# A new order of steps in the five engine tables of an audio tower kernel

## Chip, cores and metric

One Trainium2 chip, all 8 cores, one program on each with its own part of the batch and no traffic between them. The metric is the device time of the slowest core in microseconds.

## The reference

The input is x, 32 sequences of 512 steps of 128 features. Each passes one tokenizer and two layers:

```
h = batchnorm(conv3(sign(x), sign(kernel)) + bias)                 # 510 x 64
h = h + sum over 8 heads: softmax(q k' / sqrt(64)) ln(h) VO        # q, k of 32 from ln(h)
h = h + top-1 mixture of 8 experts over gelu(ln(h) W1 + b1)        # 256 hidden
h = h + (relu(causal(q k')) / row number) v Wo                     # one head
h = h + top-2 mixture of 6 three-layer experts, ln(h) as input
```

## The kernel before

Each core has four sequences, b = 0 to 3, and holds everything in SBUF. The unit of work is a step, written name@b.k, and each engine has a table of its steps (PE_STEPS, DVE_STEPS, ACT_STEPS, POOL_STEPS, SP_STEPS) that a loop at the end of its block emits in exactly that order. Nothing is reordered when the kernel runs: an engine takes its steps one by one, and a step first waits for the semaphores of what it reads and of the buffers that it overwrites. So the tables are the schedule. What each step is and how it depends on others is in the functions and the same in both kernels.

The steps of a sequence, in order of dependence:

- x is turned to signs (DVE signs, L1074), transposed on PE (xq) and copied by ACT; conv on PE, batch norm on DVE (conv, L1081). The four x_in loads, one for a sequence, go out at the start with the weights; two of them are issued behind all weights (L561 to L572).
- Layer norm: moments, POOL's inverse root (root, L682), centre and parts on DVE, then xt on PE (a transposition) and ACT. There are four of these for each sequence, numbered 1 to 4.
- Attention of 8 heads: z projects (PE, two copies on ACT at L770 and L775, the low part z_low on POOL at L692). max (32 for each sequence) computes scores only for their maxima in two banks, m_bank, and DVE takes the maximum (L1098). For each pair of heads, k = 0 to 3, the maxima become a shift (DVE, PE, ACT) that SP moves by two DMAs into a row of z_all (L611), where the scores of that pair find it. Then scores (PE), exp (ACT, L800) and ctx (PE, L1457); four ctx and eight scores for each pair. context copies the pair's result out (ACT, L809); one of its rows holds the softmax sums.
- The sums go a long way, in sequences 0 to 2: SP's sums moves them to 32 rows (4 KB, L588), DVE's sums inverts them (L1113), SP's back moves them to two rows (L598), SP's spread broadcasts each to 64 partitions (two DMAs of 128 KB, L604), and POOL's scale multiplies (L709). In sequence 3, SP broadcasts first (L592), and DVE inverts and multiplies (L1116, L1118).
- vo (PE, 32 products) needs all four scaled pairs. Then hid, gate and y (first mixture; y adds on POOL, and for two blocks of sequence 3 on DVE), zl, vl, lg, av (second attention), rh, rl, route, e1, e2, o (second mixture) and store.

Results of PE other than scores, maxima and ctx go to three banks g_bank in turn, in the order of PE's table (BANK_STEPS); a step waits until the step three places ahead in that list has been read out.

The setup of the weights is a handful of DVE steps in the midst of the first sequence: weight_peaks, weight_scales, split_rows, split_mixture, split_weights, causal_scales. SP's rows moves what split_rows writes.

The step warm@0.n issues n products of 128x128 whose result nobody reads (L1325). It waits for nothing but the start.

```
            for what, b, k in steps_of(PE_STEPS):
                steps[what](b, k)
```

Of the kernel before, what the change touches and what calls it, by code (L numbers as in the profile page):

```python
# [95 lines left out]
max@0.23 scores@0.6 scores@0.7 ctx@0.2 turn_weight_peaks@0 scores@0.8 max@0.24 scores@0.9 max@0.25 shift@0.2
scores@0.10 max@0.26 scores@0.11 max@0.27 ctx@0.3 max@0.28 scores@0.12 max@0.29 ctx@0.4 scores@0.13 max@0.30
scores@0.14 ctx@0.5 scores@0.15 xt1@1 scores@0.16 max@0.31 scores@0.17 ctx@0.6 scores@0.18 z@1.0 shift@0.3 z@1.1
scores@0.19 ctx@0.7 max@1.0 spread_weights@0 scores@0.20 max@1.1 scores@0.21 max@1.2 z@1.2 scores@0.22 ctx@0.8
z@1.3 ctx@0.9 max@1.3 z@1.4 max@1.4 scores@0.23 max@1.5 scores@0.24 max@1.6 z@1.5 max@1.7 scores@0.25 max@1.8  # L100
# [6 lines left out]
scores@1.19 ctx@1.7 scores@1.20 xq@3 scores@1.21 shift@1.3 ctx@1.8 scores@1.22 xt1@2 scores@1.23 ctx@1.9 z@2.0  # L107
xt2@0 z@2.1 ctx@1.10 max@2.0 scores@1.24 max@2.1 scores@1.25 max@2.2 z@2.2 max@2.3 scores@1.26 max@2.4 scores@1.27
max@2.5 z@2.3 max@2.6 scores@1.28 max@2.7 scores@1.29 max@2.8 z@2.4 max@2.9 scores@1.30 max@2.10 scores@1.31
max@2.11 z@2.5 max@2.12 ctx@1.11 max@2.13 shift@2.0 max@2.14 z@2.6 hid@0 max@2.15 max@2.16 z@2.7 ctx@1.12 max@2.17  # L110
scores@2.0 max@2.18 scores@2.1 max@2.19 ctx@1.13 max@2.20 ctx@1.14 shift@2.1 max@2.21 scores@2.2 max@2.22 ctx@1.15
scores@2.3 gate@0 scores@2.4 max@2.23 scores@2.5 max@2.24 y@0.0 max@2.25 scores@2.6 max@2.26 scores@2.7 max@2.27
y@0.1 scores@2.8 shift@2.2 scores@2.9 max@2.28 y@0.2 max@2.29 y@0.3 max@2.30 ctx@2.0 max@2.31 ctx@2.1 scores@2.10
shift@2.3 scores@2.11 ctx@2.2 scores@2.12 ctx@2.3 scores@2.13 vo@1 scores@2.14 conv@3 scores@2.15 ctx@2.4
scores@2.16 xt3@0 scores@2.17 ctx@2.5 scores@2.18 zl@0 scores@2.19 vl@0 scores@2.20 ctx@2.6 scores@2.21 ctx@2.7
scores@2.22 xt2@1 scores@2.23 xt1@3 scores@2.24 hid@1 scores@2.25 z@3.0 ctx@2.8 ctx@2.9 ctx@2.10 ctx@2.11 z@3.1
scores@2.26 lg@0.0 max@3.0 lg@0.1 scores@2.27 max@3.1 ctx@2.12 scores@2.28 z@3.2 lg@0.2 scores@2.29 max@3.2 z@3.3
max@3.3 scores@2.30 max@3.4 lg@0.3 scores@2.31 max@3.5 z@3.4 max@3.6 gate@1 z@3.5 max@3.7 y@1.0 max@3.8 y@1.1
shift@3.0 max@3.9 ctx@2.13 z@3.6 max@3.10 y@1.2 max@3.11 y@1.3 max@3.12 av@0 max@3.13 scores@3.0 max@3.14
scores@3.1 ctx@2.14 max@3.15 z@3.7 max@3.16 scores@3.2 shift@3.1 max@3.17 scores@3.3 max@3.18 ctx@2.15 max@3.19  # L120
# [1538 lines left out]
```

## Time and profile before

| | us |
|---|---|
| median of 3 runs | 397.48 (396.85 to 399.16) |
| profiled execution, span of its slowest core (6) | 395.3 |
| median less that span | 2.2 |
| spans of the eight cores | 392.2 to 395.3 |
| busy: PE, DVE, ACT, POOL | 338.8, 242.7, 179.8, 123.3 |
| mean granted clock of PE, core 6 | 0.914 |

The span runs from the first to the last instruction of a core. Rows give a time from the span's start, then a duration in us; a group gives its count, its busy time in us, the mean of one in ns, and the idle time of the engine before its instructions, with what ended it. The step to which an instruction belongs follows from counting the table through.

### The profile page before, as it was taken

How to read it: one execution, taken by the hardware profiler on the slowest of the kernel's cores; microseconds unless marked ns; L12 is line 12 of the kernel's file. 1: busy time of each engine (PE TensorE's matmuls, PEld its weight loads, DVE VectorE, ACT ScalarE, POOL GpSimd, SP SyncE). 2: the span in 40 equal slices, each digit the busy share in tenths (PEclk: the TensorE clock that was granted, in tenths of full speed). 3: DMA queues.
4: the chain of work that ended last, by engine and by line, in shares of the span. 5: the costliest groups of instructions: out<-in, count | busy, mean ns of one | idle time of the engine just before them, and what ended most of it. 6: DMA issues, size and time to landing. Idle time of an engine off the chain costs nothing.

```text
span 395.3 us, 5445 instructions; the slowest of 8 cores (392.2 to 395.3 us)
## 1 busy us (share of the span) xinstructions
PE 338.8 (86%) x1805; PEld 163.5 (41%) x1805; DVE 242.7 (61%) x661; ACT 179.8 (45%) x311; POOL 123.3 (31%) x202
## 2 busy tenths in 40 slices
...
DMA packets 9123, 8.24 MB, mean 21 GB/s; under 512 B 4520, under 2 KB 6760, under 8 KB 8968
## 3 DMA queue, kind: packets, MB, share of 16 engines
...
q8 instruction: 14, 0.23, 0.2%
q10 hardware_dynamic: 128, 0.20, 0.1%
q14 instruction: 13, 0.11, 0.1%
...
## 4 chain that ended last, share of the span: by engine, by line
PE 50%; DMA 18%; issue 11%; DVE 11%; POOL 4%; SPq 3%; ACT 3%; ACTq 0%; DVEq 0%; POOLq 0%
PE g_bank L1303 22%; PE c_bank L1457 9%; PE s_bank L1303 9%; DMA sums<-context 8%; PE m_bank L1303 6%; DMA z_all<-shift_rows 4%; DMA sums<-sum_rows 3%; DVE sums L1116 3%; SPq L611 2%; POOL z_all L692 1%; DMA bn_col<-bn_pack 1%; PE s_bank L1325 1%; DVE neg_max L1098 1%; POOL context L709 1%; PE g_bank L1570 1%
## 5 line engine op out<-in xcount | busy, mean ns | idle before, releaser
L800 ACT ACTIVATE probs<-s_bank,exp_scale 128x512 f32<-128x512 f32 x128 | 86.1, 688 | 87.7 <-PE s_bank L1303 80.4
L1098 DVE TENSOR_REDUCE neg_max<-m_bank 128x1 f32<-128x510 f32 x128 | 83.8, 682 | 27.2 <-PE m_bank L1303 26.6
L1303 PE MATMUL s_bank<-z_all,xt 128*128 128x512 f16 x256 | 80.6, 398 | 2.9 <-DMA z_all<-shift_rows 2.8
L1457 PE MATMUL c_bank<-probs,xn 128*64 128x512 f32 (+1 forms) x256 | 71.3, 641 | 0.0
L1303 PE MATMUL m_bank<-xt,z_all 128*128 128x510 f16 x128 | 49.9, 393 | 3.2 <-DVE neg_max L1098 3.0
L692 POOL TENSOR_TENSOR z_all<-z_whole,z_all 128x512 f16<-128x512 f32 x32 | 37.0, 1160 | 46.0 <-ACT z_whole L775 45.9
L1303 PE MATMUL g_bank<-wide,context 128*128 128x64 f32 x128 | 28.3, 422 | 25.1 <-issue 10.6
L682 POOL TENSOR_TENSOR ln_r<-ln_var,minus_half 128x4 f32<-128x4 f32 x16 | 17.5, 1091 | 90.3 <-DVE ln_var L1043 90.3
L709 POOL TENSOR_TENSOR context<-context,sums 128x512 f32<-128x512 f32 x12 | 15.4, 1287 | 81.1 <-DMA sums<-sum_rows 81.1
L1303 PEld LDWEIGHTS s_bank<-z_all,xt 128*128 128x128 f16 x256 | 21.7, 101 | 43.9 <-ACT probs L800 19.7
L1303 PEld LDWEIGHTS g_bank<-wide,context 128*128 128x128 f32 x128 | 27.6, 332 | 26.9 <-issue 10.9
L1303 PEld LDWEIGHTS m_bank<-xt,z_all 128*128 128x128 f16 x128 | 12.6, 99 | 39.0 <-DVE neg_max L1098 17.6
L1116 DVE RECIPROCAL sums<-sums 128x512 f32<-128x512 f32 x4 | 13.4, 3350 | 21.6 <-DMA sums<-context 21.6
L1457 PEld LDWEIGHTS c_bank<-probs,xn 128*64 128x64 f32 (+1 forms) x256 | 13.4, 140 | 26.6 <-issue 18.6
L770 ACT ACTIVATE z_all<-g_bank 128x512 f16<-128x512 f32 x32 | 19.2, 600 | 10.2 <-PE g_bank L1303 10.0
L775 ACT ACTIVATE z_whole<-g_bank 128x512 f32<-128x512 f32 x32 | 19.2, 601 | 7.6 <-POOL z_all L692 7.6
L863 ACT ACTIVATE e_t<-g_bank,wide 128x512 f32<-128x512 f32 x12 | 8.2, 683 | 29.8 <-PE g_bank L1303 29.8
L1303 PE MATMUL g_bank<-xt,a_w 128*128 128x512 f16 x64 | 19.9, 398 | 1.9 <-DVE a_w L944 1.7
L748 ACT ACTIVATE xt<-g_bank 128x512 f16<-128x512 f16 x16 | 9.5, 595 | 26.1 <-PE g_bank L1385 26.1
L1325 PE MATMUL s_bank<-idb 128*128 128x128 bf16 x216 | 19.0, 241 | 1.6 <-POOL idb L648 1.6
L1325 PEld LDWEIGHTS s_bank<-idb 128*128 128x128 bf16 x216 | 16.3, 110 | 6.7 <-issue 3.4
L1303 PE MATMUL g_bank<-v_l,att_t 128*128 128x64 f32 x80 | 13.1, 337 | 5.9 <-DVE att_t L1199 3.6
...
## 6 DMA issues: line engine op xcount, KB each, us to landing
...
z_all<-shift_rows SPq DMA_DIRECT2D x32, 1.0 KB
...
```

Of the source, the lines that this page charges most:

```text
L682: g.tensor_tensor(ln[which - 1]["r"][:], ln[which - 1]["var"][:], minus_half[:], ALU.pow).then_inc(factor_ready[which].sem, 1)
L692: g.tensor_tensor(z_all[:, k, 1, :], z_whole[k % 2][:], z_all[:, k, 0, :], ALU.subtract).then_inc(heads_lo_in.sem, 1)
L709: g.tensor_tensor(context[b % 2][:, p, :], context[b % 2][:, p, :], sums[p % 2][:], ALU.mult).then_inc(contexts_scaled.sem(b, p), 1)
L748: a.activation(dst(b), bank(what, b)[:].bitcast(dt)[:, 0:width], ACT.Copy).then_inc(signal_.sem, 1)
L770: a.activation(z_all[:, k, 0, :], bank("z", b, k)[:], ACT.Copy, scale=ZS).then_inc(heads_hi_in.sem, 1)
L775: a.activation(z_whole[k % 2][:], bank("z", b, k)[:], ACT.Copy, scale=ZS).then_inc(heads_whole_in.sem, 1)
L800: a.activation(probs[m % PROBS][:], s_bank[m % 2][:], ACT.Exp, scale=exp_scale[:, h:h + 1]).then_inc(probs_ready.sem, 1)
L1098: v.tensor_reduce(neg_max[:, m:m + 1], m_bank[m % M_BANKS][:, 0:T], axis=AX, op=ALU.max, negate=True).then_inc(max_ready.sem, 1)
L1116: v.reciprocal(sums[p % 2][:], sums[p % 2][:]).then_inc(sums_inverted.sem, 1)
L1303: last = t_.matmul(dst, lhs, rhs, start=start and n == 0, stop=n == len(pairs) - 1, skip_group_check=True)
L1325: t_.matmul(s_bank[1][:, 0:P], idb[:], idb[:], start=True, stop=True, skip_group_check=True)
L1457: last = t_.matmul(c_bank[s * D:(s + 1) * D, :], xn1[b % 2][0:keys, j, :], probs[(2 * q + s) % PROBS][0:keys, :], start=j == 0, stop=j == ...
```

## The change

All five tables are written anew. Each holds the same steps as before with the exception of warm: its 26 steps issued 216 products and now issue 452. No function is changed. PE's table at its beginning:

```diff
-warm@0.21 xq@0 warm@0.5 fold_heads@0.0 spread_bn@0 conv@0 fold_heads@0.1 xq@1 warm@0.9 conv@1 turn_head_peaks@0
-xt1@0 xq@2 spread_heads@0 z@0.0 z@0.1 max@0.0 max@0.1 warm@0.6 max@0.2 z@0.2 max@0.3 max@0.4 z@0.3 warm@0.3 max@0.5
+warm@0.21 spread_bn@0 fold_heads@0.0 xq@0 fold_heads@0.1 conv@0 turn_head_peaks@0 xq@1 warm@0.12 conv@1 spread_heads@0
+xq@2 warm@0.168 xt1@0 z@0.0 z@0.1 warm@0.6 max@0.0 max@0.1 z@0.2 max@0.2 z@0.3 max@0.3 max@0.4 z@0.4 z@0.5 max@0.5
```

From ctx@0.15 to vo@0:

```diff
-scores@1.2 max@1.17 ctx@0.14 scores@1.3 shift@1.1 scores@1.4 max@1.18 ctx@0.15 scores@1.5 max@1.19 scores@1.6
-ctx@1.0 scores@1.7 ctx@1.1 scores@1.8 max@1.20 scores@1.9 max@1.21 ctx@1.2 max@1.22 scores@1.10 max@1.23
-scores@1.11 ctx@1.3 max@1.24 scores@1.12 max@1.25 scores@1.13 max@1.26 shift@1.2 scores@1.14 max@1.27 scores@1.15
-max@1.28 ctx@1.4 max@1.29 ctx@1.5 max@1.30 vo@0 scores@1.16 conv@2 scores@1.17 max@1.31 scores@1.18 ctx@1.6
+z@1.1 scores@0.24 max@1.2 scores@0.25 max@1.3 max@1.4 z@1.2 ctx@0.12 max@1.5 max@1.6 scores@0.26 scores@0.27 max@1.7
+max@1.8 ctx@0.13 shift@1.0 scores@0.28 scores@0.29 max@1.9 max@1.10 ctx@0.14 scores@0.30 scores@0.31 max@1.11 z@1.3
+ctx@0.15 max@1.12 max@1.13 scores@1.0 scores@1.1 max@1.14 z@1.4 ctx@1.0 max@1.15 scores@1.2 max@1.16 scores@1.3
+max@1.17 z@1.5 ctx@1.1 shift@1.1 max@1.18 scores@1.4 max@1.19 scores@1.5 max@1.20 z@1.6 ctx@1.2 scores@1.6 max@1.21
+scores@1.7 max@1.22 scores@1.8 ctx@1.3 max@1.23 scores@1.9 scores@1.10 ctx@1.4 shift@1.2 max@1.24 scores@1.11 vo@0
```

Behind the scores of sequence 3:

```diff
-scores@3.31 ctx@3.15 y@2.1 e1@0.0 warm@0.20 e2@0.0 e1@0.1 y@2.2 e2@0.1 y@2.3 vo@3 e1@0.2 xt4@1 warm@0.9
-e2@0.2 rh@1 e1@1.0 o@0.0 rl@1 xt2@3 o@0.1 hid@3 o@0.2 warm@0.12 o@0.3 warm@0.15 xt3@2 e2@1.0 warm@0.8 zl@2 gate@3
+lg@1.2 scores@3.27 scores@3.28 ctx@3.13 scores@3.29 scores@3.30 ctx@3.14 lg@1.3 scores@3.31 av@1 ctx@3.15 xt4@0 vo@2
+rh@0 e1@0.0 warm@0.51 e1@0.1 e1@0.2 rl@0 e2@0.0 e2@0.1 warm@0.34 xt4@1 xt2@2 e2@0.2 hid@2 rh@1 warm@0.22 e1@1.0 e1@1.1
+rl@1 e1@1.2 warm@0.8 vo@3 gate@2 y@2.0 y@2.1 y@2.2 warm@0.6 xt2@3 y@2.3 hid@3 o@0.0 warm@0.14 o@0.1 o@0.2 gate@3 y@3.0
```

DVE's table at its beginning, around the setup of the weights, and behind sequence 3's maxima:

```diff
-signs@0 heads_first@0.0 heads_first@0.1 signs@1 kernel_signs@0 conv@0 moments1@0 centre1@0 heads_peak@0 parts1@0
-signs@2 heads_tops@0 conv@1 heads_split@0.0 heads_split@0.1 max@0.0 max@0.1 max@0.2 max@0.3 max@0.4 max@0.5 max@0.6
+kernel_signs@0 heads_first@0.0 heads_first@0.1 signs@0 signs@1 heads_peak@0 conv@0 heads_tops@0 conv@1 signs@2 signs@3
+moments1@0 centre1@0 heads_split@0.0 parts1@0 heads_split@0.1 max@0.0 max@0.1 max@0.2 max@0.3 max@0.4 max@0.5 max@0.6
...
-weight_tops@0 vo_first@0 max@1.0 weight_scales@0 max@1.1 max@1.2 sums@0.1 max@1.3 max@1.4 max@1.5 max@1.6 max@1.7
-max@1.8 shift@1.0 max@1.9 split_rows@0 max@1.10 max@1.11 max@1.12 max@1.13 split_mixture@0 max@1.14 max@1.15
-max@1.16 sums@0.2 max@1.17 shift@1.1 split_weights@0 max@1.18 max@1.19 max@1.20 sums@0.3 max@1.21 causal_scales@0
+shift@0.3 weight_scales@0 split_mixture@0 split_rows@0 split_weights@0 sums@0.1 causal_scales@0 max@1.0 max@1.1
+max@1.2 max@1.3 sums@0.2 max@1.4 max@1.5 max@1.6 max@1.7 max@1.8 shift@1.0 max@1.9 max@1.10 max@1.11 max@1.12 max@1.13
+max@1.14 sums@0.3 max@1.15 max@1.16 max@1.17 shift@1.1 max@1.18 max@1.19 max@1.20 max@1.21 max@1.22 max@1.23 shift@1.2
...
+centre1@1 parts2@2 parts4@1 rl@0 route@0 sums@3.3 hid@2 route_end@0 rl@1 vo@3 moments2@3 centre2@3 gate@2 gate_end@2
```

ACT's table at its beginning:

```diff
-xq@0 bn_rows@0 xq@1 xt1@0 xq@2 z@0.0 z@0.1 z@0.2 z@0.3 z@0.4 z@0.5 shift@0.0 z@0.6 z@0.7 exp@0.0 exp@0.1 exp@0.2
+bn_rows@0 xq@0 xq@1 xq@2 xt1@0 z@0.0 z@0.1 z@0.2 z@0.3 z@0.4 z@0.5 z@0.6 shift@0.0 z@0.7 exp@0.0 exp@0.1 shift@0.1
```

POOL's table at its beginning:

```diff
-z_low@1.1 z_low@1.2 z_low@1.3 z_low@1.4 z_low@1.5 scale@0.0 scale@0.1 z_low@1.6 z_low@1.7 scale@0.2 scale@0.3
-root2@0 root1@2 scale@1.0 z_low@2.0 z_low@2.1 z_low@2.2 z_low@2.3 z_low@2.4 z_low@2.5 scale@1.1 z_low@2.6 z_low@2.7
+consts@0 root1@0 z_low@0.0 z_low@0.1 z_low@0.2 z_low@0.3 z_low@0.4 z_low@0.5 z_low@0.6 z_low@0.7 root1@1 scale@0.0
+z_low@1.0 z_low@1.1 z_low@1.2 scale@0.1 z_low@1.3 scale@0.2 z_low@1.4 z_low@1.5 z_low@1.6 scale@0.3 root2@0 z_low@1.7
```

SP's whole table:

```diff
-shift@0.0 shift@0.1 shift@0.2 sums@0.0 back@0.0 spread@0.0 shift@0.3 sums@0.1 back@0.1 spread@0.1 shift@1.0 rows@0
-sums@0.2 back@0.2 shift@1.1 sums@0.3 spread@0.2 back@0.3 spread@0.3 shift@1.2 sums@1.0 back@1.0 spread@1.0 sums@1.1
-shift@1.3 back@1.1 spread@1.1 shift@2.0 sums@1.2 back@1.2 spread@1.2 shift@2.1 sums@1.3 shift@2.2 back@1.3
-spread@1.3 shift@2.3 sums@2.0 back@2.0 spread@2.0 sums@2.1 back@2.1 spread@2.1 sums@2.2 back@2.2 spread@2.2
-shift@3.0 shift@3.1 sums@2.3 back@2.3 shift@3.2 spread@2.3 sums@3.0 shift@3.3 sums@3.1 sums@3.2 sums@3.3 store@0
-store@1 store@2 store@3
+shift@0.0 shift@0.1 shift@0.2 sums@0.0 back@0.0 spread@0.0 shift@0.3 rows@0 sums@0.1 back@0.1 spread@0.1 sums@0.2
+back@0.2 spread@0.2 shift@1.0 sums@0.3 back@0.3 spread@0.3 shift@1.1 sums@1.0 back@1.0 shift@1.2 spread@1.0 sums@1.1
+back@1.1 shift@1.3 spread@1.1 sums@1.2 back@1.2 spread@1.2 shift@2.0 sums@1.3 back@1.3 spread@1.3 shift@2.1 sums@2.0
+back@2.0 spread@2.0 shift@2.2 sums@2.1 back@2.1 spread@2.1 shift@2.3 sums@2.2 back@2.2 spread@2.2 shift@3.0 sums@2.3
+back@2.3 shift@3.1 spread@2.3 shift@3.2 sums@3.0 shift@3.3 sums@3.1 sums@3.2 sums@3.3 store@0 store@1 store@2 store@3
```

## Rows read from the trace of the kernel before

**Rows 1.** The page: busy us of each engine, share of the span, instructions.

```profile
PE 338.8 (86%) x1805; PEld 163.5 (41%) x1805; DVE 242.7 (61%) x661; ACT 179.8 (45%) x311; POOL 123.3 (31%) x202
```

**Rows 2.** Groups of instructions: PE's products of vo, of av, of scores.

```profile
L1303 PE MATMUL g_bank<-wide,context 128*128 128x64 f32 x128 | 28.3, 422 | 25.1 <-issue 10.6 <-POOL context L709 8.7 <-DVE y_tmp L1178 5.8
...
L1303 PE MATMUL g_bank<-v_l,att_t 128*128 128x64 f32 x80 | 13.1, 337 | 5.9 <-DVE att_t L1199 3.6 <-ACT z_whole L775 2.2
...
L1303 PE MATMUL s_bank<-z_all,xt 128*128 128x512 f16 x256 | 80.6, 398 | 2.9 <-DMA z_all<-shift_rows 2.8
```

**Rows 3.** Stretches at the lower granted clock (column 3): first, and sum of six.

```profile
98.60:119.00 20.40, 11.71 (x55) 0.50 0.67 23
...
sum 68.20, PE 55.96; mean PE 9.33
```

**Rows 4.** Chain of waits, in order of time: start, duration, what.

```profile
68.82 7.63 DMA z_all<-shift_rows
...
77.53 0.43 PE s_bank L1303 x2
...
78.82 1.01 PE c_bank L1457 x4
...
96.66 10.63 issue
```

**Rows 5.** Timeline of SP: spread@0.2, back@0.3, spread@0.3, shift@1.2 (start, duration of issue).

```profile
83.56 1.19 SPq L604 DMA_DIRECT2D sums<-sum_rows  x2
87.77 0.69 SPq L598 DMA_DIRECT2D sum_rows<-sum_chunks  x1
94.72 1.11 SPq L604 DMA_DIRECT2D sums<-sum_rows  x2
95.87 6.66 SPq L611 DMA_DIRECT2D z_all<-shift_rows  x2
```

**Rows 6.** Timeline of POOL: scale@0.2 and scale@0.3.

```profile
94.97 1.26 POOL L709 TENSOR_TENSOR context<-context,sums 128x512 f32<-128x512 f32 x1 [14.94 <-DMA sums<-sum_rows]
105.93 1.26 POOL L709 TENSOR_TENSOR context<-context,sums 128x512 f32<-128x512 f32 x1 [9.69 <-DMA sums<-sum_rows]
```

**Rows 7.** Timeline of the start: warm@0.21, fold_heads@0.0, spread_bn@0.

```profile
1.62 2.42 PE L1325 MATMUL s_bank<-idb 128*128 128x128 bf16 x21 [1.62 <-POOL idb L648]
...
6.98 1.97 PE L1303 MATMUL s_bank<-attn_in 32*128 32x64 f32 x8
...
10.04 0.79 PE L1303 MATMUL m_bank<-bn_diag,ones 64*128 64x128 f32 x2 [1.10 <-POOL bn_diag L667]
```

**Rows 8.** DMA view of 0 to 25 us: busy tenths in 40 slices.

```profile
DMA  0003899999969879897899300000001000000000
```

**Rows 9.** Timeline of PE, late: warm@0.36.

```profile
348.75 2.17 PE L1325 MATMUL s_bank<-idb 128*128 128x128 bf16 x36
```

**Rows 10.** Stretches, all engines: z@0.0 to scores@0.0, ctx@3.15 to vo@3, vo@3 on.

```profile
19.60:32.30 12.70, 12.35 (x66) 5.63 (x67) 11.60 (x21) 8.71 (x17) 8.05 (x7) 1.00 0.00 1
...
298.50:314.30 15.80, 9.98 (x55) 4.24 (x54) 8.93 (x8) 3.23 (x5) 3.71 (x9) 0.98 0.36 17
314.30:395.30 81.00, 71.51 (x507) 48.56 (x507) 51.70 (x184) 25.70 (x44) 34.57 (x77) 0.94 0.03 8
```

**Rows 11.** Groups: DVE's maxima, and its reciprocals of sequence 3.

```profile
L1098 DVE TENSOR_REDUCE neg_max<-m_bank 128x1 f32<-128x510 f32 x128 | 83.8, 682 | 27.2 <-PE m_bank L1303 26.6 <-DVE rank L1028 0.3
...
L1116 DVE RECIPROCAL sums<-sums 128x512 f32<-128x512 f32 x4 | 13.4, 3350 | 21.6 <-DMA sums<-context 21.6
```

**Rows 12.** Stretches of DVE around weight_scales, split_rows, split_mixture, split_weights (column 2: busy).

```profile
57.00:59.60 2.60, 2.23 (x13) 1.00 0.88 27
68.00:70.00 2.00, 1.79 (x8) 1.00 0.87 27
72.00:75.00 3.00, 2.93 (x5) 1.00 0.77 25
80.00:84.50 4.50, 4.26 (x18) 1.00 0.01 2
```

More of the change, by code:

```diff
@@ L96 @@
[L96 to L100, printed above, removed]
@@ L106 @@
-max@1.28 ctx@1.4 max@1.29 ctx@1.5 max@1.30 vo@0 scores@1.16 conv@2 scores@1.17 max@1.31 scores@1.18 ctx@1.6
[L107 to L120, printed above, removed]
@@ new lines @@
+scores@1.27 scores@1.28 ctx@1.13 max@2.9 max@2.10 scores@1.29 scores@1.30 ctx@1.14 z@2.6 max@2.11 max@2.12 shift@2.0
+scores@1.31 z@2.7 ctx@1.15 max@2.13 max@2.14 xq@3 xt2@0 scores@2.0 scores@2.1 max@2.15 max@2.16 hid@0 ctx@2.0
+scores@2.2 scores@2.3 max@2.17 max@2.18 gate@0 shift@2.1 y@0.0 ctx@2.1 scores@2.4 scores@2.5 max@2.19 max@2.20 ctx@2.2
+scores@2.6 scores@2.7 scores@2.8 ctx@2.3 scores@2.9 max@2.21 scores@2.10 ctx@2.4 max@2.22 vo@1 conv@3 scores@2.11
+max@2.23 scores@2.12 ctx@2.5 scores@2.13 scores@2.14 ctx@2.6 xt2@1 max@2.24 scores@2.15 max@2.25 hid@1 ctx@2.7
```

128 lines of the change are left out of this document (68 added, 60 removed).

## The prediction

> **What bounds the kernel now.** I read the page first, then the stretches, the groups of instructions, the chain of waits and the order of the DMA issues. The page says that PE is busy for 86% of the span, 338.8 of 395.3 us [rows 1]. What costs time beside the work is PE idle and PE slow. The groups show the first: the 128 products of the four vo steps had 25.1 us of idle time ahead of them and those of the av steps 5.9 us [rows 2], 31.0 us in sum. The other 25 us of its idle time lie in the start and in short gaps. The stretches show the second: over six stretches the granted share was 0.50, which is 1.2 of 2.4 GHz, 68.2 us in sum, PE busy for 56.0 of them [rows 3]. The longest begins about 2 us into the longest wait. What PE does there would take half the time at the full clock, so up to 28 us; as part of it is paced by others I count 24 us. Waits and what the clock loses behind them come to 55 us.
>
> What the waits are for is seen in the chain and in SP's order [rows 4, 5]. vo@0 waits for scale@0.3, which needs the last spread of softmax sums. A spread is two broadcasts, 256 KB; from its issue to the multiplication that it releases it is 11.4 us (83.56 to 94.97) and 11.2 us (94.72 to 105.93) [rows 5, 6]. The small transfer issued behind the first (back@0.3, 87.77) released its successor only at 94.72, when that spread had landed too. A shift behind spread@0.1 took 7.6 us to land [rows 4], and the issue of the shift behind spread@0.3 itself took 6.66 us [rows 5]. So here small transfers wait for a spread ahead of them. I call this **the clog**.
>
> **The change, part by part.** The tables hold the same 505, 316, 265, 89 and 61 steps apart from warm; the warm products go from 216 to 452. Every other cost is thus one of place.
>
> *Start.* Three edits act together. PE now puts spread_bn ahead of fold_heads and xq@0; it ran at 10.04, as soon as POOL was through, and the other two had run before it [rows 7]. From 10.8 I get: fold_heads@0.0 1.97, xq@0 0.6 (13.4), fold_heads@0.1 1.97 (15.4), conv@0 0.8, then DVE's heads_peak 0.7, conv@0 0.9 and heads_tops 0.4 to 17.5; conv@1, behind 12 warm products (1.3), reaches DVE at 19.1 and ends at 20.0. On DVE, moments1@0 now stands behind conv@1, signs@2 and signs@3, each of which must also wait for the transposition before it: xq@2 ends at 20.9, signs@3 at 21.5, moments, centring, heads_split@0.0 and parts1@0 (4.2 in sum) at 25.7. Data are no reason to wait: the loads are over by about 14.4 us, where the DMA digits fall to 0 [rows 8]. But behind xq@2 stand 168 warm products. At the start 21 took 2.42 us, and 36 later took 2.17 us [rows 7, 9]: 19.3 us at the one pace, 10.1 at the other. Before, the pace rose about 3.9 us after z@0.0; so I take 35 slow and 133 fast, 11.4 us. They end at 32.3, over 6 us after the data are there. z@0.0 then starts at 33.4 against 19.6, and the first scores at about 45.4 against 32.3, since fifteen maxima of 0.68 on DVE fill what lies between, as before [rows 10, 11]. **+13.1 us**, bounds +11.8 and +21.
>
> The Trainium skill (TensorE: Matmul & The Clock Gate, What's actually happening) says that the slow clock is the default and that activity releases it. By that rule the 168 products are an investment. The trace agrees that the pace rises; what it buys is the four slow z products and first maxima, some 1.2 us, which are in the sum.
>
> *The setup block.* weight_scales, split_rows, split_mixture and split_weights, spread between maxima before, now stand together behind shift@0.3: by their stretches about 2.5, 1.9, 2.8 and 4.4 us of DVE [rows 12], 11.6 in sum. PE has ctx and scores of head pairs 1 and 2 to do meanwhile, so the block itself costs nothing. But SP has rows@0, which needs split_rows, ahead of sums@0.1, and DVE has sums@0.1 behind the block. Let T be shift@0.3 on PE. Rows go at T+7 to 9, the chunk of sums@0.1 lands by T+13, back and spread@0.1 follow at T+15, and the clog lasts to T+26. sums@0.2 is issued behind it at T+16 and lands no sooner; DVE has it ahead of max@1.4, which it would reach at T+17. DVE stands for 9 us, and with two banks for the maxima PE stops at max@1.6: **wait 1, 9 us**. Nothing queued behind it on either engine can pass.
>
> *Shifts behind spreads.* SP now issues shift@1.0 behind spread@0.2, 1.1 behind 0.3, 2.0 behind 1.2, 2.1 behind 1.3, 2.2 behind 2.0, 2.3 behind 2.1, 3.0 behind 2.2; the scores of a pair need its shift. The price is 11.3 us, less the work that PE has between the spread's issue and the first score. By the orders, with 0.43 us for a score (two products), 1.01 for a ctx [rows 4] and 0.68 for a maximum, what is missing is 3 us at scores@1.0, 3.5 at scores@1.8, 5 at scores@2.0, 5 at scores@3.0 and next to nothing at the other three. **Waits 2 to 5, 16.5 us**; bounds 0 and 7 x 7.6 = 53.
>
> *The vo steps.* With the shifts late, vo@0 and vo@1 come behind their last scale. vo@2 moves from the middle of pair 1 of sequence 3 to behind ctx@3.15, 39 us of PE's work behind ctx@2.15, and waits for nothing. vo@3 gets vo@2 and others ahead of it, 20 us, about what its chain needs. av@1 stands so late that its logits are done. The 31.0 us go.
>
> *What I cost at nothing.* POOL now has scale@0.1 and scale@0.2 ahead of z_low@1.3 and z_low@1.4; the copies that need those low parts (z@1.5, z@1.6) stand late enough on ACT, and without that cover ACT would stand for the rest of a spread, up to 7 us. ACT's shift@0.2 and shift@0.3 move a few exps up; the exps have slack on an engine that is busy 45% [rows 1]. SP's stores move nowhere, since each still waits for its output.
>
> *Clock.* Waits 1, 4 and 5 are long enough for a drop, as the former ones of 3.6 us and more were; 4.5 us each, 14 in sum.
>
> So waits and clock are 9 + 16.5 + 14 = 39.5 in place of 55: **-15.5 us**.
>
> *Tail.* It holds 209 warm products in place of 153: 56 x 0.060 = 3.4 us. It takes over vo@2, xt2@2, hid@2 and gate@2, which ran under the attention. On DVE, route@0 now stands ahead of sums@3.3, whose reciprocal takes 3.35 and scaling 0.69 us [rows 11]; vo@3 starts some 21 us behind ctx@3.15, where it had been 15.8. From vo@3 on PE's order holds the same amount of work within a microsecond, and that took 81.0 us [rows 10]; PE's first 7 us of it had been slow. I take **+3.5 us** for the order and +3.4 for the warm products; bounds -6 and +12.
>
> Sum: 13.1 - 15.5 + 6.9 = +4.5. On the span of 395.3 this is 399.8. The median of the runs lies 2.2 us over that span; added, 402.0 us.
>
> **Rivals.** *The queue is free for the shifts.* If the new table's spacing is right, or small transfers pass large ones, only wait 1 and its clock (13.5) stay of the 39.5: 26 less, 376 us. Against it stand back@0.3 and the shift behind spread@0.1 [rows 4, 5]; for it, that many of the 32 shifts landed in time. The Trainium skill (DMA: Bandwidth & Descriptors, Queues, rings and completion order) says that completion is not first in, first out for one issuing engine; by that rule this rival is the case. The rows here speak against it for transfers this close together. *Half of it:* waits 2 to 5 are half as long and only wait 1 drops the clock: 8.3 + 9 less, 385; with a worse tail, 389. *Only the start is milder:* if the warm products run fast from the first, or DVE's chain is as late as they are, +13.1 becomes about +7: 396, no change that can be told. *More blocks on DVE, slower:* the same that makes wait 1 holds at sums@1.2 or sums@2.1, if its chunk is issued within 11.3 us behind a spread: DVE stands, the maxima behind it too, and PE with them, 9 + 4.5 us each time: 415.5 for one. It decides if ctx@1.11 comes less than 11 us behind spread@1.1; I have it at about 8 us behind, but with most of the chunk's wait covered by z and maxima already issued. *The change isn't what it says:* the steps are the same and every wait is counted in the code by step, so there is no second effect; but the warm products aren't the same, which I have priced.
>
> **How the numbers follow.** A change of under 0.5% (2.0 us) can't be told from none. Forecast 402.0, own range 399.6 to 408: 0.40. More blocks on DVE, 410 to 422: 0.20. Start milder: 0.13. Half of it: 0.14. Queue free: 0.13. So slower 0.60, same 0.13, faster 0.27. Leaving out the case at 376 and the upper part of the blocks gives 386 to 418.
>
> **What would show it.** Right: PE warm from about 21 to 32 us and z@0.0 near 33; DVE idle for some 9 us ahead of a reciprocal of sum_chunks, soon after split_weights; the idle ahead of the vo products (25.1) under 5 us; PE's products of s_bank waiting for z_all<-shift_rows for over 10 us in sum (2.8 now [rows 2]); 1.2 GHz stretches of 40 us rather than 68. Wrong: z@0.0 before 28 us; shifts that land within 3 us of a spread's issue; a vo step that waits over 4 us; a tail from vo@3 of under 72 or over 90 us.

## The result, and the profile after

| | before | after |
|---|---|---|
| median (5 runs each) | 397.44 us | 410.9 us |
| ratio, 95% interval | | 1.0325 (1.0293 to 1.0357) |
| profiled span, core | 395.3 us, 6 | 409.8 us, 0 |

It is slower by 13.5 us, where I had forecast +4.5. One of the five executions after, of 422.84 us, fell into a slower state of the chip, and the ratio is of the fast ones alone. The slowest core is not a typical one: in the profiled execution core 0 took 409.8 us at a mean granted clock of 0.955, the other seven 402.7 to 405.3 us at 0.967 to 0.972, while the eight cores before lie within 3.1 us. By the medians of the eight cores (403.8 and 393.5 us) the new order costs some 10 us; the other 4 stand on the slowest core, which was also granted the lowest clock. Of the kernel after, the page's line of busy times:

```profile
PE 343.1 (84%) x2041; PEld 161.1 (39%) x2041; DVE 243.4 (59%) x661; ACT 180.3 (44%) x311; POOL 125.1 (31%) x202
```

Beside [rows 1], PE does 4.3 us more (236 warm products more) in a span that is 14.5 us longer. The groups show what it stands for (busy, mean ns, then the idle time ahead of them and its releasers):

```profile
L1453 PE MATMUL c_bank<-probs,xn 128*64 128x512 f32 (+1 forms) x256 | 73.2, 652 | 15.4 <-ACT probs L796 14.8
L1299 PE MATMUL s_bank<-z_all,xt 128*128 128x512 f16 x256 | 72.1, 394 | 11.7 <-DMA z_all<-shift_rows 10.7 <-ACT probs L796 0.9
L1299 PE MATMUL m_bank<-xt,z_all 128*128 128x510 f16 x128 | 45.8, 401 | 12.4 <-DVE neg_max L1094 11.9 <-ACT z_all L766 0.2
...
L1299 PE MATMUL g_bank<-wide,context 128*128 128x64 f32 x128 | 14.8, 274 | 0.0
...
L1299 PE MATMUL g_bank<-v_l,att_t 128*128 128x64 f32 x80 | 9.6, 275 | 0.0
```

Lines are 4 lower than in the kernel before; in most runs further down they are as before. The waits ahead of vo and av, 31.0 us in [rows 2], are gone, as forecast. In their place stand 10.7 us for shifts (2.8 before) and, first in the list, **15.4 us at ctx for ScalarE's exp**, of which the kernel before had none and my sum had none. Over all groups, span less busy time, PE is idle for 66.7 us (56.5 before).

The windows from z@0.0 to the first scores, from there to ctx@3.15, to vo@3, to the end (first three columns: window, length, PE busy), and then the same middle window of the kernel before:

```profile
33.30:45.80 12.50, 10.99 (x77) 5.40 (x78) 10.11 (x17) 8.54 (x17) 8.95 (x8) 1.00 0.00 0
45.80:308.90 263.10, 217.59 (x1001) 74.04 (x999) 146.41 (x356) 132.82 (x228) 66.63 (x76) 0.94 0.45 16
308.90:333.50 24.60, 23.52 (x209) 16.24 (x208) 17.45 (x52) 12.27 (x19) 2.22 (x2) 0.93 0.24 11
333.50:409.80 76.30, 67.65 (x499) 43.40 (x496) 56.96 (x202) 22.54 (x41) 39.44 (x85) 0.98 0.03 8
```

```profile
32.30:298.50 266.20, 232.21 (x1086) 93.98 (x1084) 160.58 (x419) 138.14 (x238) 69.16 (x79) 0.89 0.44 16
```

So the start is 45.8 - 32.3 = +13.5 us, the middle 263.1 - 266.2 = -3.1, and the tail, from ctx@3.15, (24.6 + 76.3) - (15.8 + 81.0) = +4.1: the whole +14.5. In the middle PE is busy for 14.6 us less, partly since vo@2 and more work moved out of it, but idle for 45.5 us in place of 34.0.

Stretches at the lower clock, first and sum of the nine, to read beside [rows 3]:

```profile
58.80:62.20 3.40, 3.24 (x7) 0.42 (x7) 0.05 (x1) 1.62 (x3) 0.00 (x0) 0.50 0.00 0
...
sum 36.90, PE 28.15 PEld 7.78 DVE 13.64 ACT 9.32 POOL 6.41; mean PE 3.13 PEld 0.86 DVE 1.52 ACT 1.04 POOL 0.71
```

The start is as walked: in PE's timeline the 168 warm products run from 21.09 to 32.35 us, and z@0.0 follows.

```profile
21.09 11.26 PE L1321 MATMUL s_bank<-idb 128*128 128x128 bf16 x168
32.19 0.39 PE L1381 MATMUL g_bank<-id,ln_parts 128*128 128x128 f16 x4
33.30 1.02 PE L1299 MATMUL g_bank<-xt,a_w 128*128 128x512 f16 x4 [0.73 <-issue]
```

Wait 1 is there in the chain of waits: the chunk of sums@0.2 is issued behind spread@0.1, takes 9.92 us, and DVE and then max@1.6 on PE follow; 6 us on, shift@1.0, issued behind spread@0.2, costs the next wait, of 1.0 us:

```profile
87.35 9.92 DMA sum_chunks<-context
...
97.30 0.34 DVE sum_chunks L1109
97.64 0.55 DVE neg_max L1094
...
98.24 0.61 PE m_bank L1299
...
104.51 6.41 DMA z_all<-shift_rows
...
170.30 4.97 DMA z_all<-shift_rows
...
246.73 8.28 DMA z_all<-shift_rows
```

The spreads ahead of the first and of the last two of these transfers, spread@0.1, 1.2 and 2.2, in SP's timeline:

```profile
86.07 1.17 SPq L600 DMA_DIRECT2D sums<-sum_rows  x2
...
163.83 1.16 SPq L600 DMA_DIRECT2D sums<-sum_rows  x2
...
243.64 1.17 SPq L600 DMA_DIRECT2D sums<-sum_rows  x2
```

The small transfer lands 11.2, 11.4 and 11.4 us after the spread was issued, however late it was issued itself. That is the clog, and as long as I had it.

And this is the wait that I had not seen, in PE's timeline at ctx@0.6 and ctx@0.7. A round of two scores and a ctx takes 2.40 us, 0.35 of it at ctx:

```profile
73.43 1.08 PE L1453 MATMUL c_bank<-probs,xn 128*64 128x512 f32 x4 [0.35 <-ACT probs L796]
74.44 1.04 PE L1299 MATMUL s_bank<-z_all,xt 128*128 128x512 f16 x4
75.82 1.08 PE L1453 MATMUL c_bank<-probs,xn 126*64 126x512 f32 x4 [0.35 <-ACT probs L796]
```

In the tables, a ctx of the kernel before stands behind the fourth score or so after the last score of its own pair (0 to 8); in the kernel after 30 stand right behind that score and 34 one score later. Ahead of 46 of the 64, PE stands idle.

### The profile page after: what moved, and what is told of

It is laid out like the page before. It is cut to its first block, busy times and chain, and to the rows that moved or that the text cites. A ratio compares the mean times of both kernels' runs of the same rounds, so it can differ in the third digit from the quotient of the medians.

```text
span 409.8 us, 5912 instructions; the slowest of 8 cores (402.7 to 409.8 us)
## 1 busy us (share of the span) xinstructions
PE 343.1 (84%) x2041; PEld 161.1 (39%) x2041; DVE 243.4 (59%) x661; ACT 180.3 (44%) x311; POOL 125.1 (31%) x202
## 4 chain that ended last, share of the span: by engine, by line
PE 50%; DVE 17%; DMA 12%; ACT 8%; issue 6%; SPq 3%; POOL 3%; ACTq 0%; DVEq 0%
PE g_bank L1299 19%; PE c_bank L1453 12%; PE s_bank L1299 8%; DMA z_all<-shift_rows 7%; ACT probs L796 5%; PE s_bank L1321 5%; PE m_bank L1299 4%; DVE neg_max L1094 3%; DMA sum_chunks<-context 3%; SPq L607 2%; DMA bn_col<-bn_pack 1%; DVE ln_stats L1034 1%; DVE ln_parts L1065 1%; DVE y_tmp L1174 1%; DVE hid_lo L1141 1%
## 5 line engine op out<-in xcount | busy, mean ns | idle before, releaser
L796 ACT ACTIVATE probs<-s_bank,exp_scale 128x512 f32<-128x512 f32 x128 | 82.9, 687 | 93.9 <-PE s_bank L1299 93.6
L1453 PE MATMUL c_bank<-probs,xn 128*64 128x512 f32 (+1 forms) x256 | 73.2, 652 | 15.4 <-ACT probs L796 14.8
L1299 PE MATMUL s_bank<-z_all,xt 128*128 128x512 f16 x256 | 72.1, 394 | 11.7 <-DMA z_all<-shift_rows 10.7
L1299 PE MATMUL m_bank<-xt,z_all 128*128 128x510 f16 x128 | 45.8, 401 | 12.4 <-DVE neg_max L1094 11.9
L688 POOL TENSOR_TENSOR z_all<-z_whole,z_all 128x512 f16<-128x512 f32 x32 | 36.9, 1169 | 58.8 <-ACT z_whole L771 53.2
L705 POOL TENSOR_TENSOR context<-context,sums 128x512 f32<-128x512 f32 x12 | 15.2, 1268 | 67.9 <-DMA sums<-sum_rows 67.9
L1321 PE MATMUL s_bank<-idb 128*128 128x128 bf16 x452 | 33.7, 236 | 1.6 <-POOL idb L644 1.6
L1321 PEld LDWEIGHTS s_bank<-idb 128*128 128x128 bf16 x452 | 31.1, 107 | 6.7 <-issue 3.3
L1453 PEld LDWEIGHTS c_bank<-probs,xn 128*64 128x64 f32 (+1 forms) x256 | 13.1, 140 | 44.9 <-ACT probs L796 39.9
L1174 DVE TENSOR_TENSOR y_tmp<-g_bank,gate 128x512 f32<-128x512 f32 x16 | 10.9, 689 | 14.1 <-PE g_bank L1299 13.5
L694 POOL TENSOR_TENSOR y_tmp<-y_tmp 128x256 f32<-128x256 f32 x14 | 10.2, 731 | 26.4 <-DVE y_tmp L1174 26.3
L1299 PE MATMUL g_bank<-mix_hi,hid_lo 128*128 128x8 f16 (+1 forms) x64 | 15.7, 285 | 0.0
L1299 PE MATMUL g_bank<-mix_lo,hid_hi 128*128 128x8 f16 (+1 forms) x64 | 15.6, 284 | 0.0
L1299 PE MATMUL g_bank<-mix_hi,hid_hi 128*128 128x8 f16 (+1 forms) x64 | 15.4, 281 | 0.0
```

Source lines behind the costliest of these rows:

```text
L688: g.tensor_tensor(z_all[:, k, 1, :], z_whole[k % 2][:], z_all[:, k, 0, :], ALU.subtract).then_inc(heads_lo_in.sem, 1)
L694: chain.link(pool, g.tensor_tensor(t[:, 0:4], t[:, 0:4], t[:, 4:8], ALU.add))
L705: g.tensor_tensor(context[b % 2][:, p, :], context[b % 2][:, p, :], sums[p % 2][:], ALU.mult).then_inc(contexts_scaled.sem(b, p), 1)
L796: a.activation(probs[m % PROBS][:], s_bank[m % 2][:], ACT.Exp, scale=exp_scale[:, h:h + 1]).then_inc(probs_ready.sem, 1)
L1174: v.tensor_tensor(y_tmp[k % 2][:], bank("y", b, k)[:].rearrange("p (e d) -> p e d", e=E0), over(gate[:, k, :, None], [P, E0, D]), ALU.mult ...
L1299: last = t_.matmul(dst, lhs, rhs, start=start and n == 0, stop=n == len(pairs) - 1, skip_group_check=True)
```

## The experiments

Every ratio is to the kernel before in the same session. One us is 0.0025 of it. After is at 1.0325. What a run gains on after is the difference of two such ratios, so it is uncertain by 1.5 to 2 us.

**The start.** e2 cuts the 168 warm products; e3 takes PE's, DVE's and ACT's order of before up to z@0.0.

```diff
-xq@2 warm@0.168 xt1@0 z@0.0
+xq@2 warm@0.36 xt1@0 z@0.0
```

> The changed kernel with the 168 warm products ahead of xt1@0 cut to 36. Theory (the products outlast what they fill): z@0.0 starts at about 27 in place of 33.3 us, since DVE's parts1@0 ends at 26.4, and the time falls by 5 to 6.5 us, to 404 to 406. Rival (they buy the fast clock for the first sequence): PE's pace is half until 30 us and more, and the gain is under 3 us.

1.0191 (1.0172 to 1.021), 5.3 us less. xt1@0 now waits for data, and the products behind it run at the slow pace (the four of z@0.0 take 1.86 us, 1.02 in after):

```profile
20.27 2.17 PE L1325 MATMUL s_bank<-idb 128*128 128x128 bf16 x36
25.14 0.61 PE L1385 MATMUL g_bank<-id,ln_parts 128*128 128x128 f16 x4 [2.70 <-DVE ln_parts L1069]
26.49 1.86 PE L1303 MATMUL g_bank<-xt,a_w 128*128 128x512 f16 x4 [0.73 <-issue]
```

```diff
-warm@0.21 spread_bn@0 fold_heads@0.0 xq@0 fold_heads@0.1 conv@0
+warm@0.21 xq@0 warm@0.5 fold_heads@0.0 spread_bn@0 conv@0 fold_heads@0.1
```

> The changed kernel with the order of before in PE, DVE and ACT up to z@0.0 (signs@3 then behind max@0.20). Theory (the start's loss is passed on whole): z@0.0 at 19.6, first scores at about 32.5, time lower by 12 to 14 us, 397 to 399. Rival (part of it is given back later, since waits for DMA or the setup of the weights then come up): lower by 4 to 9 us.

1.0007 (0.9977 to 1.0037), 12.6 us less: the start costs what I gave it (13.1), and without it the two kernels tie. So the rest of the new order neither gains nor loses, where my sum had it gain 8.6.

**The distance from scores to ctx.** e10 brings each ctx of the kernel before close to its scores, e1 and e14 move each of the kernel after one score away, and e9 only 16, in stretches that have no maxima, with 3 context steps of ACT.

```diff
-scores@2.12 ctx@2.3 scores@2.13 vo@1 scores@2.14 conv@3 scores@2.15 ctx@2.4 scores@2.16 xt3@0 scores@2.17 ctx@2.5
+scores@2.12 ctx@2.5 scores@2.13 vo@1 scores@2.14 ctx@2.6 conv@3 scores@2.15 scores@2.16 ctx@2.7 xt3@0 scores@2.17
```

> The kernel before, in which a ctx stands on TensorE behind the 4th score or so after its own pair (0 to 8), with 63 of the 64 ctx moved ahead to right behind the next score after their pair, as 34 of them stand in the kernel after, and 15 of ScalarE's 16 context steps ahead with them; nothing else moved. Theory (PE waits for the exp at ctx because the new order places it too near; that is a cost of its own): ctx waits for probs go from none to 15 to 22 us in sum (0.35 us for each, as in the after trace), and the time rises by 4 to 12 us, to 402 to 410. Rival (the waits stand where PE has slack, as DVE's maxima set the pace in the middle): the ctx waits come up, but the waits at max and scores fall by as much; within 2 us of before.

1.0352 (1.0323 to 1.038), 14.0 us more, above the range of the theory, though the waits at ctx are below its 15 to 22 us. The groups of e10: ctx has 11.4 us of idle time, and what vo and the scores had [rows 2] is within 1.5 us of what it was.

```profile
L1303 PE MATMUL s_bank<-z_all,xt 128*128 128x512 f16 x256 | 78.7, 397 | 2.8 <-ACT probs L800 2.8
L1457 PE MATMUL c_bank<-probs,xn 128*64 128x512 f32 (+1 forms) x256 | 73.5, 654 | 11.4 <-ACT probs L800 10.1
L1303 PE MATMUL m_bank<-xt,z_all 128*128 128x510 f16 x128 | 49.7, 398 | 3.4 <-DVE neg_max L1098 2.4
L1303 PE MATMUL g_bank<-wide,context 128*128 128x64 f32 x128 | 27.3, 411 | 23.6 <-POOL context L709 9.5 <-issue 8.7 <-DVE y_tmp L1178 5.3
```

So the rival is wrong: the waits at maxima and scores did not fall. But the 11.4 us are not simply part of the 14.0. Against the page of before, the span is 15.2 us longer, PE's idle time 8.6 us (waits at av, among others, fell: 5.9 to 2.0 us) and its busy time 6.6 us (345.4). What makes the busy time longer is not shown, nor what part the 15 context steps of ACT have, which moved too. Now the other way:

```diff
-scores@0.15 scores@0.16 ctx@0.7 scores@0.17 scores@0.18 ctx@0.8
+scores@0.15 ctx@0.6 scores@0.16 scores@0.17 ctx@0.7 scores@0.18 scores@0.19 ctx@0.8
```

> The changed kernel with each ctx moved behind the next score on PE (where the score isn't the first of a pair), nothing else. Theory A (the lead): in the new order a ctx follows the score whose exp it needs with one score between, so PE stands for ScalarE ahead of 46 of the 64 ctx, 15.4 us in sum; with a second score between, the exp is done in time. Then those waits fall under 3 us, and the time falls by 8 to 15 us, to 396 to 403 us. Rival (paced by others): DVE's maxima or the DMAs set the pace, the same time is spent in another wait: 407 us or more.

> The kernel after with each ctx on TensorE moved behind the next score wherever nothing that needs it stands between (as in e1_lead, the distance to its pair's last score goes from 0 or 1 to 1 or 2), and, new, the 9 context steps of ScalarE that read a moved ctx put behind the exp of that next score. Theory (e1_lead was slower because ScalarE stood at context steps whose ctx had been moved behind a score): ScalarE's waits at context go, and the time falls below after by 3 to 8 us, 403 to 407. Rival (the lead takes from the maxima what it gives to ctx, whatever ScalarE's order is): as e1_lead, 414 to 418, or within 2 us of after.

e1: 1.0471 (1.045 to 1.0492). e14, with 9 context steps of ACT moved as well: 1.039 (1.0364 to 1.0416). So about 3 us of what e1 lost came from ACT's order, but the rival holds: with all leads the kernel is still 2.6 us slower than after. Groups of e14:

```profile
L1303 PE MATMUL s_bank<-z_all,xt 128*128 128x512 f16 x256 | 80.8, 411 | 13.7 <-DMA z_all<-shift_rows 13.3 <-ACT probs L800 0.3
L1457 PE MATMUL c_bank<-probs,xn 128*64 128x512 f32 (+1 forms) x256 | 73.4, 653 | 0.5 <-ACT probs L800 0.3
L1303 PE MATMUL m_bank<-xt,z_all 128*128 128x510 f16 x128 | 47.3, 408 | 18.7 <-DVE neg_max L1098 17.0 <-ACT z_all L770 0.9
```

The 15 us at ctx are gone; waits at maxima grew by 6.3 us, those at PE's shift steps from under 0.3 to 5.8, and those at scores by 2.0: together nearly as much as was gained. The mean of a score's product went from 394 to 411 ns, and the core's mean granted clock was 0.941, against 0.955 in after.

> The changed kernel with 16 ctx, all in stretches of PE's table without maxima, moved behind the next score, and three of ScalarE's context steps moved with them, so that ScalarE does not stand for them. Theory (short waits for exp): a round of two scores and a ctx took 2.40 us with 0.35 us of waiting; it becomes 2.0. 5 rounds in sequence 0, where the gain is lost again at the wait for shift@0.3 and for the weights on DVE; 10 rounds in sequence 3, where it stays: lower by 3 to 5 us, 406 to 408. Rival (the rounds are paced by ScalarE or by other waits): within 1.5 us.

1.0209 (1.0178 to 1.0239), 4.6 us less, with ctx waits at 10.0 us. Where no maxima stand, the lead pays. Where they do, e14 shows the wait come up again at the maxima, for DVE.

**A peak that two engines wait for.** In the kernel after turn_weight_peaks waits 2.47 us on PE for DVE, and behind it DVE stands 3.55 us for its next maximum, while the clock falls (timelines of PE and of DVE):

```profile
57.23 0.27 PE L1334 MATMUL g_bank<-id,amax 128*7 128x128 f32 x1 [2.47 <-DVE amax L970]
...
59.85 1.98 PE L1453 MATMUL c_bank<-probs,xn 128*64 128x512 f32 x4 [0.16 <-ACT probs L796]
```

```profile
62.40 1.92 DVE L1094 TENSOR_REDUCE neg_max<-m_bank 128x1 f32<-128x510 f32 x3 [3.55 <-PE m_bank L1299]
```

```diff
-max@0.24 turn_weight_peaks@0 scores@0.4 scores@0.5 xt1@1 scores@0.6 ctx@0.2 max@0.25
+max@0.24 scores@0.4 scores@0.5 xt1@1 scores@0.6 ctx@0.2 turn_weight_peaks@0 max@0.25
```

> The changed kernel with PE's turn_weight_peaks@0 moved from ahead of scores@0.4 to behind ctx@0.2. Theory (PE and DVE wait for each other there: 2.5 us of PE for weight_peaks, then 3.6 us of DVE for max@0.25, which stands behind it on PE): the 2.5 us go, with them the 3.4 us at 1.2 GHz at 58.8; shift@0.3 on PE comes 3 to 5 us earlier and the time falls by 2 to 4 us, to 407 to 409. Rival (another limit of the same stretch comes up, DVE's own work, or the time is given back at the wait for sums@0.2): within 1.5 us of 410.9.

1.0209 (1.0169 to 1.0248), 4.6 us less, more than expected.

**The maxima between the scores.** e8 does to the kernel before what the new order does with maxima.

```diff
-scores@0.9 max@0.25 shift@0.2 scores@0.10
+scores@0.9 max@0.25 shift@0.2 max@0.26 max@0.27 scores@0.10
```

> The kernel before with one part of the change alone: in 20 places of PE's table the maxima that stood between or behind the last two scores ahead of a ctx stand ahead of both, as the new table has it. Theory (short waits for exp): PE now waits about 0.35 us ahead of some 20 ctx, 5 to 8 us in sum; where PE sets the pace it is lost: slower by 3 to 6 us than before. Rival (the stalls for the sums and the DMAs absorb it, or DVE gets its maxima earlier and wins it back): within 1.5 us of before.

1.0021 (0.9999 to 1.0043): no cost that can be told, with 3.0 us more of waits at maxima. The maxima's place, at the old distance of ctx, is not the cause.

**The transfers.** e4 takes DVE's block of wait 1 away; e11 issues that chunk ahead of the spread on SP.

```diff
 max@1.3
-sums@0.2
 max@1.4 max@1.5 max@1.6 max@1.7 max@1.8 shift@1.0
+sums@0.2
```

> The changed kernel with DVE's sums@0.2 moved from ahead of max@1.4 to behind shift@1.0. Theory (the clog reaches PE by way of DVE): the wait of 7.1 us at max@1.6 goes, with it the 10.3 us at 1.2 GHz behind it; scale@0.2 comes about 5 us later, so scores@1.0 waits longer for its shift: lower by 3 to 8 us net, 403 to 408. Rival (the same wait comes up at scores@1.0 in full, as its shift stands in SP's queue behind spread@0.2): within 2 us of 410.9.

```diff
-back@0.1 spread@0.1 sums@0.2 back@0.2
+back@0.1 sums@0.2 spread@0.1 back@0.2
```

> The kernel after with one step of SP moved: sums@0.2 ahead of spread@0.1, so that the gather of the sums is not issued behind the 256 KB spread. Theory (the small gather lands late, 9 us after its issue, because it stands behind a spread in the DMA queues): DVE's sums@0.2 starts near 90 in place of 97.3, the wait at max@1.6 (7 us) goes, shift@1.0 is issued some 7 us earlier, and the time falls by 2 to 5 us. Rival (the gather waits for engines that are busy with something else, rows@0 among it, or the order of the issues is not what sets the landing): sums@0.2 still starts after 95 and nothing changes, within 1 us of after; or spread@0.1 now is the one late, and scale@0.1 with vo@0 behind it, which gives it back.

1.0307 (1.0277 to 1.0338) and 1.0292 (1.0264 to 1.0319): 0.7 and 1.3 us less, neither clear of the intervals. In e4 the scores wait for 20.4 us in place of 11.7. In e11 the chunk is quick and DVE has it at 85.39, but now back@0.2, issued 2 us behind the spread, is what comes late (SP's timeline: it is issued at 85.75, and the spread that waits for it at 94.76), and the scores' wait grows to 20.1 us:

```profile
83.16 0.53 SPq L588 DMA_DIRECT2D sum_chunks<-context  x1
83.73 1.17 SPq L604 DMA_DIRECT2D sums<-sum_rows  x2
85.75 0.69 SPq L598 DMA_DIRECT2D sum_rows<-sum_chunks  x1
94.76 1.11 SPq L604 DMA_DIRECT2D sums<-sum_rows  x2
95.91 6.64 SPq L611 DMA_DIRECT2D z_all<-shift_rows  x2
```

The small transfer that follows a spread pays, whichever it is. e7 puts all nine shifts ahead of their spreads:

```diff
-spread@0.2 shift@1.0 sums@0.3 back@0.3 spread@0.3 shift@1.1
+shift@1.0 spread@0.2 sums@0.3 back@0.3 shift@1.1 spread@0.3
```

> The changed kernel with each pair of neighbours spread, shift in SP's table exchanged (9 pairs), so that no shift stands in the queue behind the spread just ahead of it. Theory (the clog): the waits of scores for their shift, 10.7 us in four places, fall under 2 us, the drops of the clock behind them go as well; the spreads come 1 to 6 us later, which the vo steps, without a wait now, have room for: time lower by 7 to 13 us, 398 to 404. Rival (the spread is what counts, its delay comes out at vo and at DVE's sums): within 3 us of 410.9 or higher, with waits of over 5 us ahead of vo.

1.0829 (1.0799 to 1.0859), 20 us more. The scores wait for 1.0 us only, but SP now stands at each shift until ACT has it ready, with the spread behind it (spread@0.2 goes out at 105.24 us, 99.51 in after). Maxima wait for 17.0 us (12.4 in after), vo for 4.8 and shift@2.3 on PE for 9.5.

e15 asks whether SP's queue is what is full, by issuing the spreads from POOL, each ahead of its scale.

```diff
             for what, b, k in steps_of(SP_STEPS):
+                if what == "spread":
+                    continue
...
             def scale_contexts(b, p):
-                pool.wait_ge(sums_moved[p % 2].sem, sums_moved[p % 2].at(b, p // 2))
+                pool.wait_ge(rows_moved[p % 2].sem, rows_moved[p % 2].at(b, p // 2))
+                for s in range(2):
+                    pool.dma_start(sums[p % 2][s * D:(s + 1) * D, :], sum_rows[p % 2][s:s + 1, None, :]
+                                   .broadcast_to([1, D, 512])).then_inc(sums_spread[p % 2].sem, 16)
+                pool.wait_ge(sums_spread[p % 2].sem, sums_spread[p % 2].at(b, p // 2))
```

> The kernel after with the 12 spreads (2 transfers of 128 KB each) issued by POOL ahead of the scale step that reads them, on POOL's own queue, and no spread on SP. Theory A (a small transfer is late because it stands behind a spread in SP's queue): shift@0.3, back@0.2 and the like land within 3 us of their issue, SP's issue of a shift takes 1.3 us in place of 4 to 6.7, the scores' and maxima's waits at sequence borders fall from 24 us to under 10, and the time falls by 4 to 9 us. Rival B (the 16 DMA engines or the port of the one source partition are what is busy): the latencies stay at 9 to 11 us and the time stays within 2 us of after. Rival C (POOL's issue itself is slow, or its step is reached late): the scale steps end later, and vo@0 waits; the time rises.

1.1285 (1.1258 to 1.1311), 38 us more: rival C, as POOL stands for 10 us from each spread to its scale, with z_low behind it. It still answers the question. POOL issues spread@0.1 at 91.46 and has it at 102.81; SP issues shift@1.0 at 94.13, on a queue of its own, and the scores that need it start at 102.96 (timelines of POOL, SP and PE):

```profile
91.46 1.07 POOL L706 DMA_DIRECT2D sums<-sum_rows  x2
102.81 1.26 POOL L709 TENSOR_TENSOR context<-context,sums 128x512 f32<-128x512 f32 x1 [10.28 <-DMA sums<-sum_rows]
```

```profile
94.13 1.27 SPq L605 DMA_DIRECT2D z_all<-shift_rows  x2
```

```profile
102.96 1.89 PE L1303 MATMUL s_bank<-z_all,xt 128*128 128x512 f16 x4 [2.67 <-DMA z_all<-shift_rows]
```

So a shift behind a spread is late on another queue too, and SP's queue is not what holds it; what the two share behind the queues is not shown.

**Together.** e12 has the start order of before, e5 and e9; e13 adds e11's edit and, in 12 places, maxima put between the scores; e18 adds one swap on SP, and e19 a second.

> The kernel after with three edits together, each run alone before: the start order of before (12 us), turn_weight_peaks behind ctx@0.2 (4.7 us), the 16 leads of ctx in stretches without maxima (4.7 us). If the three causes are independent: 411 less 21.4, 388 to 392, which is below the kernel before by 1.5 to 2.3%. Rival (they overlap: the middle's waits are paced by DVE, whichever of them is taken away): 394 to 398, no better than before.

> e12_three with two edits more: SP's sums@0.2 ahead of spread@0.1, and in 12 segments of TensorE the maxima between the last scores instead of ahead of them, so that more time lies between a score and its ctx. If the waits for exp that are left (10 us) and wait 1 (7 us) are worth what they show: 3 to 8 us below e12_three, 382 to 388. Rival (max waits fill what is freed, as in e1_lead): within 2 us of e12_three, or above it.

e12: 0.9889 (0.9866 to 0.9912), the first below before. The three gave 12.6, 4.6 and 4.6 alone, 21.8 in sum, and give 17.3 together, so they overlap by a fifth. That is short of the 388 to 392 us expected, and better than the rival. e13: 0.9821 (0.9795 to 0.9848), 2.7 us below e12, under the 3 to 8 expected.

```diff
-back@0.2 spread@0.2 shift@1.0 sums@0.3
+back@0.2 shift@1.0 spread@0.2 sums@0.3
```

> e13_all (390.6) with shift@1.0 ahead of spread@0.2 on SP, and nothing else moved. Theory (the wait at scores@1.0 is the shift's transfer standing behind a spread on SP): the shift is issued near 79 and lands by 84 in place of 93.7, the 8.7 us wait at scores@1.0 falls under 3 us, spread@0.2 and what follows it on SP come no later than before, as SP waits until 82.3 for it anyway, and the time falls by 3 to 8 us, 383 to 388. Rival (as with e4, e11 and, for all nine, e7: the wait moves on, to scores@1.8 or to the maxima): within 2 us of e13_all.

> e18 with shift@1.1 ahead of spread@0.3 too. Theory: the wait at scores@1.8 (4.5 us) goes as well, 381 to 386. Rival: SP now stands at shift@1.1 with spread@0.3 ready behind it, so scale@0.3 and vo@0 come 3 to 6 us later and TensorE waits there: the same as e18 or 1 to 5 us above it.

e18: **0.9686 (0.9664 to 0.9709)**, 12.5 us faster than the kernel before, 5.4 below e13, and the best of all. At shift@1.0 SP would have waited for back@0.2 anyway, so the spread leaves at 82.33 in both. PE of e13 ahead of scores@1.0, then PE of e18 in the same stretch:

```profile
84.36 0.60 PE L1303 MATMUL m_bank<-xt,z_all 128*128 128x510 f16 x2
93.66 1.89 PE L1303 MATMUL s_bank<-z_all,xt 128*128 128x512 f16 x4 [8.70 <-DMA z_all<-shift_rows]
```

```profile
84.81 1.03 PE L1303 MATMUL s_bank<-z_all,xt 128*128 128x512 f16 x4
...
94.48 0.61 PE L1303 MATMUL m_bank<-xt,z_all 128*128 128x510 f16 x1 [5.24 <-DVE neg_max L1098]
```

Of 8.7 us, 5.2 come back at a maximum, where DVE waits for the chunk of sums@0.3, issued at 85.11, 2.8 us behind the spread. e19: 0.9753 (0.9733 to 0.9774), 2.7 us worse than e18: there SP does hold a spread for the shift, and vo@0 waits 4.48 us. That was its rival.

> e13_all (390.6) with the leads of e14_lead_act for all ctx in place of the 16, and the maxima between the scores wherever a segment allows. If the waits for exp are worth what they show (8.2 us left in e13_all): 382 to 387. Rival (as in e1_lead): 393 to 397.

> e13_all (390.6) with the spreads on POOL's queue as in e15_pool_spread. If SP's queue makes the waits at scores@1.0 to scores@1.8 (21.5 us of scores waits in e13_all): 380 to 386. If not: within 2 us of e13_all; if POOL's issue is slow: above it.

e16: 1.0097 (1.0069 to 1.0125), 11 us above e13 and beyond its rival too: the loss of e14 in kind, and a larger one. Its cores, which all run the same order, differ with the clock they were granted; what makes the clock differ is not shown:

```profile
core 0: 401.2 us, clock 0.938
core 1: 389.2 us, clock 0.975
```

e17: 1.0924 (1.0892 to 1.0956), as e15.

## Why the prediction was wrong

- **Start, +13.1:** right. +13.5 by the marks, 12.6 by e3; z@0.0 at 33.3 against 33.4. There is luck in the last digit: 35 slow and 133 fast products at my own two paces are 12.1 us, not the 11.4 that I wrote; they took 11.26.
- **The setup block and wait 1, 9 us:** right in mechanism and place; 7.1 us at max@1.6. But it was worth next to nothing: e4 and e11 took it away and the wait came up at the next shift. The block of weight_peaks, which I had not walked, cost 4.6 us.
- **Waits 2 to 5, 16.5 us:** right in mechanism, smaller in size. At the four places I named they are 1.0, 4.4, 3.1 and 2.2 us, 10.7 in sum, and elsewhere none is over 1 us. With wait 1, 17.8 us against 25.5.
- **vo and av, 31.0 us:** gone, as forecast.
- **Clock:** 36.9 us at 1.2 GHz against 40 forecast, and half of PE's busy time in it is 14.1 us against 14. The sum is right, the places are not: nine stretches, of which the longest stands at wait 1 (10.3 us) and the others are of 3.4 us or less; one is at the peaks, which I had not walked.
- **Tail, +6.9:** +4.1, from two misses against each other. vo@3 starts 24.6 us behind ctx@3.15, where I had 21. From vo@3 on it is 76.3 us, where the sum leaves about 83: there the new order has 94 warm products in place of 133.
- **The step that failed is "waits and clock are 39.5 in place of 55: -15.5 us".** It costed the exps at nothing, as having "slack on an engine that is busy 45%". A busy share says nothing of the time from a score to its ctx. The new order cuts that distance from about four scores to none or one, and PE waits at 46 of 64 ctx, 15.4 us in sum. e10 shows that the shorter distance makes the kernel before 14.0 us slower. The 2.5 us that PE waits at the peaks were missing too (e5: 4.6 us).
- **Luck hid part of it.** The terms that I had are 7.1 + 10.7 + 14.1 = 31.9 us in place of 39.5, and with the 15.4 and 2.5 it is 49.8: by these items -5.2 in place of -15.5. In time, middle and tail together were to give -15.5 + 6.9 = -8.6 us and gave +1.0.
- **What stays open.** In the kernel after the wait at ctx can't simply be taken back: with all leads (e1, e14, e16) waits at the maxima and at the shift steps came in its place. e5 and e9 give back 4.6 us each alone, but together 4.7 on top of e3 (e12). So how the 9.6 us that middle and tail lack are shared between ctx, peaks and the clock is not settled.
- **Rivals.** 410.9 us lies in the range of "More blocks on DVE", but that did not happen: behind max@1.6 no maximum waits for more than 0.9 us. No rival had the wait at ctx.

The rival that the queue is free for shifts was wrong: small transfers finish no sooner than the 256 KB ahead of them (9.92 us in after, 9.0 in e11), even from two queues (e15). The Trainium skill (DMA: Bandwidth & Descriptors, Queues, rings and completion order) says that completion is not first in, first out for one issuing engine, and I took that for this rival. The same section says that on each DMA engine the write that signals a transfer's end lands only after every earlier write of that engine, across its queues. The trace agrees with that sentence: the small transfers looked at here (after, e11, e13, e15) were in use 11.0 to 11.5 us after the issue of the spread ahead, whichever queue it was on.
